# Around the first normalisation: statistics aggregated in two parts, fewer dummy products, block 0 normalised by two engines, its low part of y by VectorE

### What does this kernel compute?

```python
def _gn(v, G=32, eps=1e-5):              # 8 channels a group
    g = v.reshape(B, G, C // G, H, W)
    m, s = mean(g), var(g)               # over channels of the group, rows, columns
    return (g - m) / sqrt(s + eps)

# layer 0: an involution, on _gn(x)
y = einsum('oc,bchw->bohw', w1, x) + b1          # 256 -> 64 channels
y = depthwise 3x3(y, wd) + bd
w = einsum('oc,bchw->bohw', w2, y) + b2          # 16 groups x 9 taps, per pixel
out = sum over the 9 taps of shifted x * w
x = x + out
# layer 1: linear attention, 8 heads, softplus features, on _gn(x)
x = x + attention(_gn(x))
```

### What does the change do?

- The statistics of the first 12 transfers (22 of 32 blocks) are aggregated as soon as they are there, and the result is written, as one entry of count, mean and count times variance, over the last entry of block 21; the aggregation after the last load reads 63 numbers a half instead of 192.
- Two dummy products follow the second group average instead of four.
- ScalarE normalises half 0 of block 0 alone; VectorE does half 1 of it and block 1, in five pieces, the first row of block 1 first. TensorE waits for both.
- For block 0 the subtraction on TensorE (y_rest) is gone: VectorE computes the low part from the sum in PSUM, the bias and the high part, in two instructions, after its work on the centre taps (centre_parts).

```diff
+EARLY = 12
             def y_low_out(b):
-                act.wait_ge(y_less, b + 1)
+                act.wait_ge(y_less, b)
                 y_part(b, 1).then_inc(y_evac, 1)
...
-                normalise(0, 0)
+                normalise_first()        # xn of half 0 only, ACT
...
                         y_high_out(s + 1)
-                        y_low_out(s + 1)
+                        if s >= 0:
+                            y_low_out(s + 1)
...
+            early_blocks = sum(LOADS[:EARLY])
+            early_at = early_blocks * 6 - 3
+            def stats_early():
+                dve.drain()
+                for h in range(HALVES):
+                    nc.vector.bn_aggr(early_var[:, h, :], stats[:, h, 0:early_blocks, :].rearrange("p t s -> p (t s)"))
+                dve.drain()
+                flat = stats[:, :, :, :].rearrange("p h t s -> p h (t s)")
+                nc.vector.memset(flat[:, :, early_at:early_at + 1], float(early_blocks * BP))
+                nc.vector.tensor_copy(flat[:, :, early_at + 1:early_at + 2], early_var[:, :, 0:1])
+                nc.vector.tensor_scalar(flat[:, :, early_at + 2:early_at + 3], early_var[:, :, 1:2], float(early_blocks * BP), None, ALU.mult)
...
-                    ins = nc.vector.bn_aggr(mean_var[:, h, :], stats[:, h, :, :].rearrange("p t s -> p (t s)"))
+                    ins = nc.vector.bn_aggr(mean_var[:, h, :], stats[:, h, :, :].rearrange("p t s -> p (t s)")[:, early_at:])
...
-                for h in range(HALVES):
-                    ins = nc.vector.tensor_scalar(xn[:, 1, h, :, :].rearrange("p r c -> p (r c)"), X[:, h, BP:2 * BP],
-                                                  gn_rstd[:, h:h + 1], gn_shift[:, h:h + 1], ALU.mult, ALU.add)
-                ins.then_inc(xn_ready, 1)
+                normalised(1, 0, slice(0, 1))      # block, half, rows
+                normalised(1, 1, slice(0, 1))
+                normalised(0, 1, slice(0, BR)).then_inc(xn_first, 1)
+                normalised(1, 0, slice(1, BR))
+                normalised(1, 1, slice(1, BR)).then_inc(xn_first, 1)
                 nc.vector.reciprocal(gn_std[:, :], gn_rstd[:, :]).then_inc(std_in, 1)
...
-            image_stats(WEIGHTS_AFTER + 2, len(LOADS))
+            image_stats(WEIGHTS_AFTER + 2, EARLY)
+            stats_early()
+            image_stats(EARLY, len(LOADS))
             groupnorm_start()
...
+                def y_first_low():
+                    dve.wait_ge(y_high, 1)
+                    yp = ps[:, Y_BANK, :].rearrange("p (r c) -> p r c", r=BR)
+                    inner = slice(1, 1 + COLS)
+                    nc.vector.scalar_tensor_tensor(y_slots(1, 1)[:, :, inner], yp[:, 0:2, :], b1_s[:, :], y_slots(0, 1)[:, :, inner],
+                                                   ALU.add, ALU.subtract)
+                    nc.vector.scalar_tensor_tensor(y[CR:P, 1, 0, inner], yp[CR:P, 2, :], b1_s[CR:P, :], y[CR:P, 0, 0, inner],
+                                                   ALU.add, ALU.subtract).then_inc(y_evac, 1)
...
                 centre_parts()
+                y_first_low()
                 block_steps(step)
...
             groupnorm(0)
-            keep_busy(INV_BANK + 1, WARM_UP + 1)
+            keep_busy(INV_BANK + 1, WARM_UP - 1)
...
-                    pe.wait_ge(xn_ready, min(b + 2, NB))
+                    pe.wait_ge(xn_ready, min(b + 1, NB - 1))
+                    if b < 2:
+                        pe.wait_ge(xn_first, b + 1)
...
                         for f in range(FILLS):
                             fill(0, 0, f)
-                        y_rest(0)
                         depthwise(0, 0)
```

More of the change, by code:

```diff
@@ L132, in two_block_kernel @@
         mean_var = sb("mean_var", [P, HALVES, 2])
+        early_var = sb("early_var", [P, HALVES, 2])
         gn_mean = sb("gn_mean", [P, 2])
@@ L248, in two_block_kernel @@
         xn_ready = sem("xn_ready")
+        xn_first = sem("xn_first")
         std_in = sem("std_in")
@@ L501, in normalise, with normalise_first @@
                 ins.then_inc(xn_ready, 1)
+            def normalise_first():
+                nc.scalar.activation(xn[:, 0, 0, :, :].rearrange("p r c -> p (r c)"), X[:, 0, 0:BP],
+                                     ACT.Identity, bias=gn_shift[:, 0:1], scale=gn_rstd[:, 0:1]).then_inc(xn_ready, 1)
             def y_high_out(b):
@@ L719, in groupnorm_end, with normalised @@
                 dve.drain()
-                for h in range(HALVES):
-                    ins = nc.vector.tensor_scalar(xn[:, 1, h, :, :].rearrange("p r c -> p (r c)"), X[:, h, BP:2 * BP],
-                                                  gn_rstd[:, h:h + 1], gn_shift[:, h:h + 1], ALU.mult, ALU.add)
-                ins.then_inc(xn_ready, 1)
+                def normalised(block, h, rows):
+                    pixels = slice(block * BP + rows.start * COLS, block * BP + rows.stop * COLS)
+                    return nc.vector.tensor_scalar(xn[:, block, h, rows, :].rearrange("p r c -> p (r c)"), X[:, h, pixels],
+                                                   gn_rstd[:, h:h + 1], gn_shift[:, h:h + 1], ALU.mult, ALU.add)
+                normalised(1, 0, slice(0, 1))
[3 more added lines that the diff above has]
+                normalised(1, 1, slice(1, BR)).then_inc(xn_first, 1)
                 nc.vector.reciprocal(gn_std[:, :], gn_rstd[:, :]).then_inc(std_in, 1)
@@ L1150, in less @@
                         return mm(yp[lane, rows, :], neg_ident[lane, lane], high, start=False, stop=True, skip_group_check=True)
-                    if b == 0:
-                        less(slice(CR, P), slice(2, 3), y[CR:P, 0, 0:1, inner])
                     if ahead(b, 1):
```

### What did one profiled run look like?

One profiled execution on the slowest core, in us unless ns is written; L12 is line 12 of the kernel. 1 busy time (PEld: TensorE's weight loads), 2 busy tenths in 40 slices (PEclk: granted clock), 3 DMA queues, 4 the chain that ended last, 5 costly groups with the idle time before them and its releaser, 6 DMA issues.

```text
span 800.5 us, 15319 instructions; the slowest of 8 cores (794.7 to 800.5 us)
## 1 busy us (share of the span) xinstructions
PE 713.3 (89%) x5740; PEld 589.8 (74%) x5740; DVE 672.3 (84%) x924; ACT 545.8 (68%) x1125; POOL 465.7 (58%) x272
## 2 busy tenths in 40 slices
PE   1007899999999999999986999999999999999997
PEld 0004799999999999999974777777777677777775
DVE  5776799999999999999997999999998355555555
ACT  0001477777666667677653888888888899999994
POOL 0500599999999999999972444444332344445443
PEclk9656999999999999999998999999999999999999
DMA  8990000000000000000004877877879365655653
GB/s 235 328 321 34 2 1 2 2 1 2 1 2 1 1 2 1 2 1 1 2 1 106 165 184 187 182 183 183 185 184 208 110 210 183 212 192 204 211 197 119
DMA packets 109680, 86.97 MB, mean 109 GB/s; under 512 B 70692, under 2 KB 87976, under 8 KB 109608
## 3 DMA queue, kind: packets, MB, share of 16 engines
q1 hardware_dynamic: 109608, 86.01, 38.4%
HBM read 35.39 MB, written 33.82 MB: 86 GB/s over the span
## 4 chain that ended last, share of the span: by engine, by line
PE 63%; DVE 22%; issue 5%; SPq 4%; DMA 3%; ACT 1%; DVEq 1%; POOLq 0%; ACTq 0%
PE ps L1219 17%; PE ps L1330 10%; PE ps L1184 8%; PE ps L1379 7%; PE ps L1213 6%; DVE arena L972 5%; DVE arena L951 5%; DVE ps L979 5%; PE ps L1129 4%; SPq L343 4%; PE ps L1169 3%; PE ps L1391 3%; DMA X<-x_in 3%; DVE arena L963 3%; DVE arena L876 2%
## 5 line engine op out<-in xcount | busy, mean ns | idle before, releaser
L876 DVE TENSOR_TENSOR arena<-ps,arena 128x1536 f32<-128x1536 f32 (+1 forms) x192 | 296.2, 1573 | 10.9 <-PE ps L1213 6.1
L422 POOL TENSOR_TENSOR place<-arena 128x1536 f32<-128x1536 f32 x32 | 111.0, 3468 | 61.0 <-DVE arena L876 61.0
L435 POOL TENSOR_TENSOR arena<-arena 128x512 f16<-128x512 f32 x64 | 74.5, 1164 | 122.2 <-DVE arena L963 122.2
L445 POOL TENSOR_TENSOR arena<-arena 128x512 f32<-128x512 f32 x64 | 81.2, 1268 | 98.7 <-ACT arena L661 98.7
L1219 PE MATMUL ps<-consts,arena 128*128 128x128 f32 x896 | 116.2, 278 | 1.6 <-DVE arena L876 1.1
L422 POOL TENSOR_TENSOR arena<-arena 128x1536 f32<-128x1536 f32 x31 | 107.7, 3476 | 9.4 <-DVE arena L876 9.3
L1219 PEld LDWEIGHTS ps<-consts,arena 128*128 128x128 f32 x896 | 100.9, 143 | 15.0 <-issue 12.8
L1310 PE MATMUL ps<-arena 128*128 128x258 f16 x768 | 96.0, 274 | 6.9 <-DVE arena L985 1.2
L1299 PE MATMUL ps<-wk_parts,arena 128*128 128x256 f16 x768 | 94.2, 272 | 3.7 <-POOL arena L435 3.7
L1310 PEld LDWEIGHTS ps<-arena 128*128 128x128 f16 x768 | 69.0, 96 | 33.7 <-DVE arena L985 23.0
L1330 PE MATMUL ps<-arena,place 128*128 128x512 f16 x384 | 88.4, 379 | 0.0
(11 more groups left out here) (152 smaller groups left out, 1362.1 us busy)
## 6 DMA issues: line engine op xcount, KB each, us to landing
x_store<-arena SPq DMA_DIRECT2D x64, 256.0 KB, 2.5
arena<-x_store SPq DMA_DIRECT2D x64, 256.0 KB, 3.0
out_dram<-X SPq DMA_DIRECT2D x31, 512.0 KB, 3.0
X<-x_in SPq DMA_DIRECT2D x13, 1024.0 KB, 23.6
X<-x_in SPq DMA_DIRECT2D x6, 512.0 KB, 16.4
arena<-arena SPq DMA_TRANSPOSE x64, 3.1
consts<-consts_in SPq DMA_DIRECT2D x1, 616.0 KB
out_dram<-X SPq DMA_DIRECT2D x2, 256.0 KB, 2.1
```

Source lines behind the costliest of these rows:

```text
L422: nc.gpsimd.tensor_tensor(total, prod[:, rows, 0:KW, :], prod[:, rows, 2 * KW:TAPS, :], ALU.add).then_inc(sum_two, 1)
L435: nc.gpsimd.tensor_tensor(x_parts[:, u % X_SLOTS, 1, :, :, :].rearrange("p t h m -> p (t h m)"), xs[:, u % 2, :, :, :].rearrange("p t h m ...
L445: nc.gpsimd.tensor_tensor(q_sb[:, par, h, :], q_sb[:, par, h, :], q_act[:, par, h, :], ALU.add).then_inc(q_ready, 1)
L876: return nc.vector.tensor_tensor(prod[:, r:r + 2, tap:tap + taps, :].rearrange("p r k (g c) -> p r k g c", c=GC), weight[:, :, weights_at: ...
```

### How fast was the old version?

| what | value |
|---|---|
| time, median of 3 runs (lowest, highest) | 802.86 us (800.84, 802.88) |
| profiled execution: its own time; span of its slowest core (core 3) | 802.45 us; 800.5 us |
| spans of cores 0 to 7 | 797.0, 797.9, 798.6, 800.5, 797.6, 795.0, 798.1, 794.7 us |
| busy share: PE, DVE, ACT, POOL | 89%, 84%, 68%, 58% |
| first large multiplication of VectorE (L876) starts, core 3 | 84.07 us |
| idle time of VectorE ahead of its last stretches of statistics, from 52.91, 55.94 and 59.54 us, each ended by a load | 0.67, 0.56, 1.13 us |
| granted clock from 68 to 76 us, cores 0 to 7 | 0.79, 1.00, 1.00, 0.53, 0.79, 1.00, 1.00, 1.00 |

### What happened to the run time?

Run time stayed within half a per cent, down by 0.22%.

| | before | after |
|---|---|---|
| median of 22 runs (lowest) | 801.94 us (800.34) | 800.12 us (798.88) |
| ratio | | 0.9978, 95% interval 0.9971 to 0.9985 |
| slowest core of the profiled execution | 800.5 us | 796.9 us |
| mean of S over its 8 cores | 15.79 us | 14.12 us |
| mean of span minus the first multiplication's start | 715.9 us | 716.0 us |

The kernel became 1.8 us faster (0.22% of 801.94). One run of before (865.81 us) stands far above the others, and such disturbed runs are left out of this ratio and of all others here.

What follows compares the result with a forecast made beforehand. Block 0's unpipelined chain from last load to first weights sets the start of everything behind it. Gains of 3.0 us on core 3 and about 1.4 elsewhere, less clock cost, leave about 2 of 802.9: 800.8 us, 798.3 to 803.3.

Steps and rivals of the forecast that it cites:

- The aggregation was to gain 1.1 us: Aggregation after the last load: 63 numbers instead of 192, 0.8 us left of 1.90, a gain of 1.1.
- its early part nothing to cost: Early aggregation: about 2 us of work in VectorE's gaps of 0.67, 0.56 and 1.13 us, so no cost.
- y was to start 1.1 us earlier: Start of y on core 3: about 75.1 instead of 76.2 us with four dummies instead of eight, 1.1 gained.
- 0.5 us later on the others: Start of y on cores at full clock, whose dummies already ended by about 73.5: a loss of some 0.5 us.
- gain of the fewer dummies: Before y on core 3: four dummy instructions end near 73.5 us, where eight ran to 76.05 at 1.2 GHz.
- the core of the forecast: Core 3, whose dummies ran at 1.2 GHz; total gain there put at 3.0 us, about 1.4 on the others.
- The low part was to gain 0.8 us: Low part of y: two VectorE instructions of about 0.6 us replace 0.46 of TensorE and 0.9 of ScalarE.
- A later rise of the clock: From y on: the 1.52 us of y would partly run at half speed, costing up to 1.3 us.
- The slow ending that was feared: Clock stays at 1.2 GHz through y, depthwise products, first weights; their 6.4 us double, about 806 us; slower: chance 0.07.
- The sum: Block 0's chain: gains of 3.0 us on core 3, about 1.4 on others; about 2 after the clock's cost.
- the new gate: Before y: the standard deviation, made by VectorE after five pieces instead of two, about 1.75 us, y near 75.1.

### Why the prediction held, and where it was off

The forecast was 800.8 us in a range of 798.3 to 803.3, a gain of about 2 us; measured were 800.12 us and a gain of 1.8.

**The main cause.** The kernel became faster because the chain that block 0 must pass, from the last statistics to VectorE's first multiplication, became 1.67 us shorter in the mean of the cores (15.79 to 14.12), and all that follows moved up with it. The largest part is the aggregation in two parts: with that alone undone the chain took 15.56 us and the kernel 0.9996 of before (0.9982 to 1.0009). The low part on VectorE is the second: with it alone undone the step from y to the depthwise products took 3.88 us again on six cores of eight, instead of 3.37, and the ratio was 0.9988 (0.9976 to 1.0000) instead of 0.9978 (0.9971 to 0.9985). By the times alone that difference could be chance; by the chain it is not. Of the other two parts one brought nothing that can be measured, and one took something.

**The aggregation was to gain 1.1 us, and its early part nothing to cost.** Right in the main. The last aggregation fell from 1.90 to 0.74 us, 1.16 less. Of that 1.04 reached the second group average, mainly because on three cores of eight the first average now stood behind the three dummies ahead of it, by 0.3 to 0.6 us; before the change the longer aggregation hid them. The early part fits into VectorE's waits for loads: on 29 of the 40 cores of five kernels that have it VectorE still waits for a load behind it, and on the other 11 the last aggregation came 3.35 us in the mean behind TensorE's first dummy, which the last load but one sets off, against 3.29 us on the 24 cores of kernels without it.

**y was to start 1.1 us earlier on the core whose dummies ran at 1.2 GHz, and 0.5 us later on the others.** The mechanism was right, its split over cores too coarse. After the change y waits everywhere for the product with the standard deviation and starts 2.44 us after the shift; where the dummies had been fast it had started after 1.83 us, so that is a loss of 0.61. But on five of eight cores of before, not one, the dummies had held y back, by 0.3 to 1.8 us. Two of these five showed a granted clock of 0.79, and two showed 1.00 while their dummies ran slower than at full clock. The forecast took from this a gain of the fewer dummies. In the run that had four dummies again and the rest in place, that gain wasn't there: the chain took 14.05 us, against 14.12. The longer way through the reciprocal, whose product starts 2.2 us behind the shift, hid them on every core, but none of these cores had dummies as slow as the core of the forecast. With two dummies as the only change the kernel took 0.9995 of before (0.9986 to 1.0005).

**The low part was to gain 0.8 us.** A term too large: it gained 0.51 (3.88 to 3.37 us from y to the depthwise products). The two VectorE instructions were put at 0.6 us and took 0.49 and 0.36, with 0.1 us of handing over: 0.95 from the end of the high part to the depthwise products, against the 1.46 of TensorE and ScalarE before. With a subtraction back in TensorE's queue, two of eight cores took 5.4 and 5.5 us there, because it stands behind the turned copies of the normalised rows that TensorE makes after y, which took up to 1.97 us instead of 1.09 in the fallen clock.

**A later rise of the clock was to cost up to 1.3 us.** Right in kind, small in size here. In the changed kernel one core of eight fell from full clock to 0.50 behind the start of y, and lost 0.7 us; the mean of eight lost 0.1. The slow ending that was feared, the clock at 1.2 GHz through the whole chain, came on no core of the changed kernel. With two dummies as the only change it came for part of the way: four cores of eight took 4.25 to 5.59 us from y to the depthwise products instead of 3.88, which gave back 0.41 of the 0.70 us that fewer dummies had gained at y.

**The sum.** 3.0 us for one core and 1.4 for seven was the wrong picture of a right total. By this chain the cores gained between nothing (core 7, 14.73 to 14.69) and 3.4 us (core 2, 17.26 to 13.87). That the total fits so well is in part luck. By the forecast's own terms the step from the second group average to y would have lost 0.3 us in the mean of the cores, 1.1 gained on one and 0.5 lost on seven, and it gained 0.2; the low part gained 0.3 less than forecast; and the 2 us were set between 3.0 and 1.4 without a weight that was worked out. The first two misses went in opposite directions.

**What the forecast didn't ask.** It named the new gate, the reciprocal behind five pieces, and took it as given. That gate is the largest loss that the runs found: with block 0 normalised by ScalarE alone again the kernel took 0.9962 of before (0.9948 to 0.9975), and with the reciprocal of 0.16 us ahead of the five pieces 0.9967 (0.9956 to 0.9978), the chain 13.24 and 13.10 us. Both took 11.04 us from the second group average to the first multiplication, against 11.77, so the idea to divide the block over two engines was worth nothing by itself. The place of a short instruction that another engine waits for cost 0.65 us; the rest of the 1.02 us between 14.12 and 13.10 is the clock of one core behind y and a stretch ahead of the edit, which differs from execution to execution.

Cutting the work into pieces has a price of its own. The five pieces take 1.84 us for 1536 elements a partition. Two of 512 took 1.00, at which rate as many elements would take 1.50: a price of 0.34 us. The Trainium skill, "VectorE: DVE Perf Modes", section "The TRN2 errata", says that instructions reading on-chip memory pay a fixed latency each, so that small ones are dear by the element. The trace agrees: 128 elements took 0.34 us and 512 took 0.54.

### What carries over to other kernels?

In a stretch where one block passes from engine to engine, follow the chain instruction by instruction, and ask of every wait what stands in front of its releaser in that engine's queue: a short result that another engine waits for goes ahead of bulk work of its own engine. Work on partial data (an aggregation of what is already there) belongs into the waits for loads, if the rest is then small; when that makes a result come earlier, look whether filler work now stands ahead of the instruction that takes it. Read such a stretch on all cores, not on the slowest alone, since the clock's state differs between them; and test each part of a change by undoing it, as here one of four gained most, one nothing, and one lost.

### What did the runs show of the hardware?

The granted clock recorded for a core can say 1.00 where the products run at half speed. Core 2 of the kernel before, windows and timeline:

```profile
68.00:74.00 6.00, 6.00 (x12) 3.07 (x10) 2.40 (x12) 1.93 (x4) 0.00 (x0) 1.00 0.00 0
```

```profile
69.08 5.14 PE L1077 MATMUL ps<-consts 128*128 128x384 f32 x8
```

Four dummies in 5.14 us are 1.28 us each, as on core 3 at a granted 0.50, where four took 5.10 us; at full clock four take 2.83. The Trainium skill, "TensorE: Matmul & The Clock Gate", Part 1, warns that the clock's trace events have been seen to be unreliable; these rows bear it out, and the spacing of equal products is the better witness.

From the start of y on, a fallen clock, or one that had not yet risen, lengthened the chain by over 0.1 us on 10 of the 32 cores of four kernels with two dummies (after 1, aggregation whole 3, low part as before 2, two dummies alone 4). It did so on none of the 32 of four others: before and the one with four dummies again, and two in which y came earlier, with ScalarE's block and with the reciprocal first. The same page of the Trainium skill says in Part 1 that the default state is throttled and that activity releases it. That goes with the two of these four that have more dummies; the other two have as few as the first group. Whether it is the length of one idle time of TensorE or the sum of several that decides here isn't settled: no run changed that alone.
